# Waits for the last two gate-and-up tiles moved into the first down block

## The diff under test

`wait_low(pe, 0, i)` waits until the low part of tile i of batch 0 is written (its high part is written before it). Before, TensorE waits for tiles 4 and 5 ahead of the first down block, and tiles are finished in order. After, it waits for tile 3 ahead of the first product of that block, for tile 4 ahead of that tile's products, and for tile 5 ahead of its one product. The products and their order are unchanged; `product` is written out as a loop. The diff, whole:

```diff
                     if m == MC - NT:
                         pe.wait_ge(ffn_hi_ready, NPIECE)
-                        for i in range(MC - 2, MC):
-                            wait_low(pe, 0, i)
                     if m >= MC - NT:
                         t = m - (MC - NT)
                         wait_free(pe, "down", 0, t)
-                        fills(product(ps("down", 0, t)[:, 0:C],
-                                      [x for i in range(MC) for x in down_pairs(0, t, i, with_low)]), "down", 0, t)
+                        for i in range(MC):
+                            if t == 0 and i in (0, MC - 2, MC - 1):
+                                wait_low(pe, 0, max(i, MC - 3))
+                            for j, (lhsT, rhs) in enumerate(down_pairs(0, t, i, with_low)):
+                                last = pe.matmul(ps("down", 0, t)[:, 0:C], lhsT, rhs, start=(i, j) == (0, 0),
+                                                 stop=i == MC - 1 and j == with_low)
+                        fills(last, "down", 0, t)
```

## The computation

```python
def _qlinear(x, wq, scale):
    W = (wq.astype(jnp.float32) - ZERO_POINT) * scale[:, None]
    return jnp.einsum('bsd,hd->bsh', x, W)
...
gate = jax.nn.silu(_qlinear(x, wq_gate, s_gate))
up = _qlinear(x, wq_up, s_up)
return _qlinear(gate * up, wq_down, s_down)
...
x = x + ga * attention(h)
h = _layernorm(x, axis=-1) * (1 + cb) + sb
x = x + gb * ffn(h)
```

## The kernel as it stood

| | |
|---|---|
| time, median of 3 | 91.31 us |
| the profiled execution: time, span | 91.31 us, 89.6 us |
| TensorE products (PE), busy | 81.5 us, 91% |
| TensorE weight loads (PEld), busy | 70.9 us, 79% |
| VectorE (DVE) | 66.5 us, 74% |
| ScalarE (ACT) | 54.4 us, 61% |
| GpSimd (POOL) | 23.7 us, 26% |

### Its profile

The page is one execution under the profiler, slowest core; times in us unless marked ns, Lnnn a source line. Parts: engine busy times, 40 slices in busy tenths (PEclk is TensorE's granted clock), DMA queues, the critical chain, the costliest instruction groups (busy, mean ns, idle before and its releaser), DMA issues.

```text
span 89.6 us, 1576 instructions
## 1 busy us (share of the span) xinstructions
PE 81.5 (91%) x545; PEld 70.9 (79%) x545; DVE 66.5 (74%) x161; ACT 54.4 (61%) x108; POOL 23.7 (26%) x37
## 2 busy tenths in 40 slices
PE   5985978989999999999999999999999599999960
PEld 5974765866778989979989898888888489999950
DVE  2357699869798455969999598569978898449680
ACT  1404393898597468994869995496868642534000
POOL 6022041745999600000004060300700003330300
PEclk9999999999999999999999999999999999999999
DMA  1789999992000000000000000000000001101143
GB/s 37 208 295 376 405 378 325 310 299 12 0 0 4 0 0 4 0 7 0 0 0 0 0 7 0 0 0 0 0 4 0 0 7 56 61 0 59 48 136 123
DMA packets 7945, 7.08 MB, mean 79 GB/s; under 512 B 2944, under 2 KB 6912, under 8 KB 7936
## 3 DMA queue, kind: packets, MB, share of 16 engines
q1 hardware_dynamic: 7392, 6.96, 24.5%
q10 hardware_dynamic: 544, 0.00, 0.3%
HBM read 5.91 MB, written 1.05 MB: 78 GB/s over the span
## 4 chain that ended last, share of the span: by engine, by line
PE 51%; DVE 13%; ACT 8%; issue 4%; POOL 1%; DVEq 0%; ACTq 0%
PE bank L880 31%; PE bank L1071 6%; PE bank L1033 5%; DVE inc_ring L779 4%; PE bank L890 4%; ACT work L535 3%; ACT exp_ring L528 2%; PE bank L979 2%; DVE stats L607 2%; DVE x_tok L735 1%; PE bank L898 1%; PE bank L921 1%; ACT xn L496 1%; POOL rstd L400 1%; DVE h_full L643 1%
## 5 line engine op out<-in xcount | busy, mean ns | idle before, releaser
L1033 PE MATMUL bank<-act_hi,ffn_hi 128*128 128x512 f32 x44 | 13.5, 395 | 0.0
L1033 PE MATMUL bank<-act_lo,ffn_hi 128*128 128x512 f32 x44 | 13.4, 393 | 0.0
L779 DVE SCALAR_TENSOR_TENSOR inc_ring<-bank,suT,exp_ring 128x512 f32<-128x512 f32 (+1 forms) x12 | 9.0, 750 | 5.3 <-ACT exp_ring L528 2.6
L528 ACT ACTIVATE exp_ring<-bank,sgT 128x512 f32<-128x512 f32 (+1 forms) x12 | 8.0, 679 | 5.8 <-PE bank L1033 5.8
L400 POOL TENSOR_TENSOR rstd<-var_eps,neg_half 128x4 f32<-128x4 f32 x4 | 4.1, 1018 | 25.1 <-DVE var_eps L616 25.1
L415 POOL TENSOR_TENSOR act_lo<-h_full,act_hi 128x512 fp32r<-128x512 f32 x4 | 6.0, 1509 | 17.3 <-ACT h_full L508 17.3
L880 PE MATMUL bank<-work,act_hi 128*128 128x256 f32 (+1 forms) x48 | 10.2, 325 | 0.1
L1033 PEld LDWEIGHTS bank<-act_lo,ffn_hi 128*128 128x128 f32 x44 | 8.3, 188 | 1.8
L535 ACT ACTIVATE work<-inc_ring 128x512 fp32r<-128x512 f32 (+1 forms) x12 | 7.5, 627 | 3.6 <-DVE inc_ring L779 3.6
L1033 PEld LDWEIGHTS bank<-act_hi,ffn_hi 128*128 128x128 f32 x44 | 7.9, 189 | 1.4
L880 PEld LDWEIGHTS bank<-work,act_hi 128*128 128x128 f32 x48 | 7.3, 188 | 1.2 <-issue 0.3
(11 more groups left out here) (97 smaller groups left out, 171.6 us busy)
## 6 DMA issues: line engine op xcount, KB each, us to landing
x_tok<-in_L_attn_x SPq DMA_DIRECT2D x4, 256.0 KB, 4.7
wm<-in_L_wmod SPq DMA_DIRECT2D x1, 1024.0 KB, 7.9
out<-qT SPq DMA_DIRECT2D x8, 128.0 KB, 1.9
w_int<-in_L_ffn_wq_down SPq DMA_DIRECT2D x1, 704.0 KB, 8.9
w_int<-in_L_ffn_wq_gate SPq DMA_DIRECT2D x1, 640.0 KB, 9.7
w_int<-in_L_ffn_wq_up SPq DMA_DIRECT2D x1, 640.0 KB, 10.4
wm<-in_L_wmod SPq DMA_DIRECT2D x2, 256.0 KB, 5.3
w_nat<-in_L_attn_Wk SPq DMA_DIRECT2D x1, 256.0 KB, 4.7
```

What stands on the lines that cost most here:

```text
L528: last = act.activation(silu_ring[r, i % RING, :], ps("gate", b, m)[r, :], ACT.Silu, scale=sgT[r, m:m + 1])
L779: last = dve.scalar_tensor_tensor(gu_ring[r, i % RING, :], up, suT[r, m:m + 1], silu_ring[r, i % RING, :], ALU.mult, ALU.mult)
L1033: last = pe.matmul(ps(name, b, m)[:, :], up_weight(weight, names.index(name), k, m), act[:, k, tok], start=step is steps[0], stop=step is ...
```

## Timing with the edit

Run time went down by 1.2%.

| | before | after |
|---|---|---|
| undisturbed runs beside each other, ratio | 1 | 0.9884, 95% interval 0.9845 to 0.9923 |
| the profiled execution: time, span | 91.31 us, 89.6 us | 90.21 us, 88.5 us |
| last output on VectorE starts | 86.98 us | 85.87 us |

The fastest runs of the two kernels, 91.00 and 90.17 us, are 0.83 us apart. The median of all four runs, 91.16 us, can't be set beside that: two runs took 90.17 and 90.21 us and two, which the comparison leaves out, 92.11 and 92.18.

A forecast was written before the change was run, and what follows sets the result against it. TensorE was taken as the pacing engine, with one hole ahead of the first down block. 91.31 - 1.10 = 90.2 us, with perhaps 0.05 lost to the new waits, gave 90.25 us, range 89.9 to 90.8.

The forecast's parts named there:

- the fifth tile doesn't matter: First down block on TensorE: only the sixth tile holds it; the fifth's low part, done at 68.91 us, allows a start at 69.73.
- ten products cover the wait: First down block: ten products at 0.12 us put the sixth tile's request at 70.93 us, after its release at 70.83.
- it reaches the end: Behind the first down block the chain of waits is TensorE alone until the outputs, so the 1.10 us shortens the total.
- what the hole costs: TensorE's stop ahead of the first down block: starting at 69.73 us instead of 70.83 gains 1.10 us.
- The waits inside the block: The two tile waits between the first down block's products on TensorE: perhaps 0.05 us lost.
- VectorE's multiplication for the fourth tile of batch 1: VectorE's gate-and-up of the fourth tile: held by its predecessors to a gain of some 0.24 us.
- The 0.25 us from the end of the low part to the first product: Ahead of the first down block: TensorE's products begin 0.25 us after VectorE ends the sixth tile's low part.
- ScalarE's 1.16 us: ScalarE's idle time ahead of its activation at 73.36 us: 1.16 us, just enough to follow the earlier block.

## Afterwards

### Why the prediction was right, and where its terms were off

**The cause.** The kernel gained 1.1 us because ten of the eleven products of the first down block, which accumulate into one token tile, no longer stand behind VectorE's low part of the sixth tile, which only the eleventh reads. In the trace before, TensorE idled 0.94 us for that instruction. From the last pair of hidden products (those for gate and up) ahead of the block to the first pair behind it 2.95 us passed, and 1.77 us after. With the sixth tile's wait moved alone it was 1.77 us too, with that wait put back and the rest of the change kept 2.82 us. With the waits left in front and the low part written earlier it was 1.78 us: what costs is not the place of the wait, but a wait for something that isn't done.

**Right: the fifth tile doesn't matter.** The prediction said that only the sixth tile holds the block, as the fifth was done at 68.91 us and the block could start at 69.73. The two runs that moved one wait each bear it out: 1.77 us without the fifth tile's move, 2.82 us with it alone.

**Right: ten products cover the wait.** It put the request for the sixth tile at 70.93 us, against a release at 70.83. In the run after, the request came at 70.99 and the release, taking 0.25 us from the end of the low part as before, at about 70.67. So 0.3 us were to spare instead of 0.1, since VectorE was 0.16 us earlier in that run and TensorE 0.07 later. That this count decides was shown by asking after four products: TensorE stopped inside the block, and the block took 1.70 us instead of 1.32.

**Right: it reaches the end.** The chain of waits behind the block was TensorE alone, and the last output on VectorE moved by 1.11 us. The profiled time moved from 91.31 to 90.21 us; 90.25 was forecast. That the two agree to a few hundredths is luck: the interval of the ratio allows a gain of 0.7 to 1.4 us.

**Mis-sized: what the hole costs.** The prediction priced it at 1.10 us, the block's earlier start. It also costs 0.07 us behind the restart: the first block took 72.22 - 70.83 = 1.39 us before and takes 1.32 after. So the hole was worth 1.18 us, and the 0.07 us by which TensorE arrived later in the run after made the sum come out, by luck. In the trace before, the first weight load of the block starts with the release, 0.03 us ahead of its product; after, it starts 0.22 us ahead of it, while hidden products still run. Weight loads before:

```profile
70.80 1.37 PEld L880 LDWEIGHTS bank<-ffn_hi,work 128*128 128x128 f32 x11 [1.34 <-issue]
```

and after:

```profile
69.57 1.49 PEld L1063 LDWEIGHTS bank<-ffn_hi,work 128*128 128x128 f32 x11
```

The Trainium skill, in "TensorE: Matmul & The Clock Gate", section "Architectural detail: the array is 16× 32×32, not 1× 128×128", says that TensorE's queue can pull weight loads ahead of products in flight. The lead of 0.22 us agrees with that.

Before, with the wait ahead of the first load, the lead was 0.03 us. The other runs go the same way: with the sixth tile's wait put back the lead was 0.03 us and the block took 1.39 us; asked for after four products, load and product started together and 0.09 us was lost; with the low part written earlier the lead was 0.10 us and the block took 1.32 us, with no loss. That the lost lead makes the 0.07 us is an inference from these rows; no run changes the lead alone.

**Mis-sized: small terms.** The waits inside the block were given 0.05 us; they cost none that shows (1.32 us with and without). VectorE's multiplication for the fourth tile of batch 1 was to be held by the instructions ahead of it to a gain of 0.24 us; it gained 74.29 - 73.77 = 0.52 us. Neither is on the path. The 0.25 us from the end of the low part to the first product, read rightly from the trace before, is no constant: it was 0.14 us with the sixth tile's wait put back and 0.05 us with that tile asked for after four products.

**The idle time of a row is not the loss.** The 0.94 us that the timeline lists runs from a modelled end of the last hidden product. Starts gave 1.10 us and the whole stretch 1.18.

The Trainium skill, in "Perfetto Trace Analysis", section "Tensor Engine Instruction (MATMUL, LD_WEIGHTS)", says that the reported end of a product is estimated. The traces fit that: a row of hidden pairs is listed as 0.62 us long and followed after 0.46.

The Trainium skill, in "Perfetto Trace Analysis", section "Per-instruction lifecycle: what the profiler-reported window actually captures", says that the spreading of a semaphore falls outside the reported windows. The traces fit that too: from the end of the sixth tile's low part to the weight load that it releases 0.22 us pass in the kernel before (70.58 to 70.80) and 0.05 us where that tile is asked for after four products, with no row for either. How much of this is the semaphore and how much the other waits ahead of the block isn't shown.

### What to carry to other kernels

Where an engine idles ahead of a block of products that accumulate, find out when each operand is done and which product is the first to read it: a wait belongs at that product, and the late operand's products belong last. The gain can be worked out ahead: the release time less the time at which the operand would be asked for, where the request may be put off by as many products as can run before it (here ten at 0.12 us against a lateness of 1.10). Finishing the operand earlier can do as much: with the low part written before another tile's multiplication, the stretch took 1.78 us with the waits left in front. Reckon from start to start, not by the idle column, and check that the engines fed by the block have idle time to follow: ScalarE's 1.16 us shrank to 0.21.

### What was unexpected

The runs of one kernel differ by more than this change is worth (25 executions of the kernel before took 91.19 to 93.49 us), and one place where the profiles show it is the landing of the last stores. With the sixth tile's wait moved alone, the last VectorE instruction ended at 86.06 us, earlier than with the whole change (86.29), and yet the span was 89.6 us and not 88.5. The waits of the DMA queue (us in total, times, longest us), in that run:

```profile
SPq L108 <- DMA out<-qT: 2.8, 1, 2.8
```

and after the whole change:

```profile
SPq L108 <- DMA out<-qT: 1.4, 1, 1.4
```

With the sixth tile asked for after four products it was 3.0 us, with a span of 90.4. In both runs the engines had finished earlier than before the change, and the wait for the last outputs took twice as long. In both, the last bytes moved slowly: with the sixth tile's wait moved alone at 7 to 20 GB/s from 87.95 to 88.70 us, some 8 KB by an estimate from these rates, where after the whole change the last burst went at 109 GB/s. For a change of 1 us the profile's starts (1.77 and 2.82 us from pair to pair, 1.70 us for the block) told the theories apart where times with intervals some 1.5% wide could not. Why the stores sometimes land later isn't shown by any run here.
